# Linear attention as one ladder with tokens on partitions, expert numbers read ahead, a norm moved, and a rational convolution's scaling on ScalarE

**Profile.** One profiled execution on the slowest core, in us unless ns is written; L12 is line 12 of the kernel. 1 busy time (PEld: TensorE's weight loads), 2 busy tenths in 40 slices (PEclk: granted clock), 3 DMA queues, 4 the chain that ended last, 5 costly groups with the idle time before them and its releaser, 6 DMA issues. The chain is left out here.

```text
span 793.4 us, 13082 instructions
## 1 busy us (share of the span) xinstructions
PE 627.2 (79%) x4746; PEld 416.8 (53%) x4746; DVE 513.7 (65%) x1368; ACT 324.5 (41%) x635; POOL 243.7 (31%) x217
## 2 busy tenths in 40 slices
PE   3297656566788788999889899998877876998796
PEld 3175545454577554232238688787432221985453
DVE  1035678656274567878874788747866888744675
ACT  1032201253355564454423555431324369842154
POOL 6611661321230020100115576725110156700320
PEclk9799869788899957899999999969787899999979
DMA  7850443100200002000010000001300010000002
GB/s 210 275 163 9 107 121 95 69 2 2 56 1 1 1 0 72 1 1 0 1 37 7 7 14 14 8 7 26 107 1 1 1 37 0 1 3 1 1 1 54
DMA packets 18944, 30.06 MB, mean 38 GB/s; under 512 B 6466, under 2 KB 15810, under 8 KB 18242
## 3 DMA queue, kind: packets, MB, share of 16 engines
q1 hardware_dynamic: 16322, 19.80, 9.0%
q0 software_dynamic: 2560, 9.44, 3.9%
HBM read 27.25 MB, written 1.05 MB: 36 GB/s over the span
## 5 line engine op out<-in xcount | busy, mean ns | idle before, releaser
L166 POOL TENSOR_TENSOR norm_rstd<-norm_var,minus_half 128x16 f32<-128x16 f32 x16 | 47.1, 2946 | 301.8 <-DVE norm_var L160 301.8
L1311 ACT ACTIVATE m_g<-PS,w_slot 128x512 f32<-128x512 f32 x96 | 60.7, 684 | 70.0 <-PE PS L1364 69.8
L1253 DVE TENSOR_TENSOR m_gw<-m_g,PS 128x512 f32<-128x512 f32 x96 | 61.0, 677 | 16.3 <-ACT m_g L1311 8.4
L1364 PE MATMUL PS<-m_xT,w_slot 64*128 64x512 f32 x192 | 65.6, 666 | 4.2 <-ACT m_g L1311 4.1
L1388 PE MATMUL PS<-m_gw,w_slot 128*64 128x512 f32 x192 | 57.0, 663 | 1.2 <-DVE m_gw L1253 1.2
L106 PE MATMUL PS<-w_base 128*128 128x128 f32 x342 | 50.0, 299 | 2.9 <-PEq L2770 1.6
L106 PEld LDWEIGHTS PS<-w_base 128*128 128x128 f32 x342 | 42.9, 154 | 10.3 <-issue 7.9
L267 PE MATMUL PS<-w_base,tok_windows 128*128 128x128 f32 x128 | 21.4, 330 | 27.8 <-DMA tok_windows<-in_emb,tok_ids 14.1
L328 DVE COPY tok_windowsT<-PS 128x512 f32<-128x512 f32 x16 | 11.1, 691 | 42.6 <-PE PS L267 21.6
L1372 PE MATMUL PS<-m_gT,m_sel 48*128 48x512 bf16 x96 | 24.0, 412 | 16.8 <-DVE m_gw L1253 12.3
L2156 ACT COPY rat_xf<-PS 64x512 f32<-64x512 f32 x32 | 33.4, 1043 | 5.4 <-PE PS L2209 5.0
(11 more groups left out here) (339 smaller groups left out, 1597.9 us busy)
## 6 DMA issues: line engine op xcount, KB each, us to landing
rff_routed<-in_routed SPq DMA_DIRECT2D x64, 129.0 KB, 2.1
w_slot<-in_w_rat SPq DMA_DIRECT2D x1, 1525.0 KB, 11.9
w_slot<-in_w_win SPq DMA_DIRECT2D x1, 1378.5 KB, 6.2
w_slot<-in_w_m SPq DMA_DIRECT2D x1, 1329.0 KB, 5.7
w_slot<-in_w_early SPq DMA_DIRECT2D x1, 1092.0 KB
rat_inv<-in_rat_taps SPq DMA_DIRECT2D x1, 1024.0 KB, 7.5
rat_hf<-in_rat_taps SPq DMA_DIRECT2D x1, 1024.0 KB, 7.9
out<-H SPq DMA_DIRECT2D x8, 128.0 KB, 2.2
```

What stands on the lines that cost most here:

```text
L166: nc.gpsimd.tensor_tensor(N.rstd[:], N.var[:], C.minus_half[:], ALU.pow).then_inc(S["norm_rstd"], 1)
L1253: nc.vector.tensor_tensor(gw[:, i % 2, half, :], g[:, i % 2, half, :], gate_bank[half], ALU.mult)\
L1311: nc.scalar.activation(g[:, i % 2, half, :], hid_bank[(n - 1) % 3], ACT.Gelu, bias=b1[:, s:s + 1])\
L1364: nc.tensor.matmul(hid_bank[n % 3], w1[lane(half), s, :], pair_of(xT, pair)[lane(half)], start=True, stop=True).then_inc(S["hid_ps"], 1)
```

**Old kernel.**

- time, median of 3 (lowest to highest): 798.19 us (795.15 to 806.88)
- the profiled execution: its time, its span: 795.64 us, 793.4 us
- TensorE busy / weight loads: 627.2 us (79%) / 416.8 us
- VectorE busy: 513.7 us (65%)
- ScalarE busy: 324.5 us (41%)
- GpSimd busy: 243.7 us (31%)
- mean granted TensorE clock: 0.891

**Computes.**

```python
def _layernorm(x, axis=-1, eps=1e-05):
    m = jnp.mean(x, axis=axis, keepdims=True)
    v = jnp.var(x, axis=axis, keepdims=True)
    return (x - m) / jnp.sqrt(v + eps)

# linear attention, 8 heads of 8
q = jax.nn.elu(q) + 1.0
k = jax.nn.elu(k) + 1.0
k_sum = k.sum(axis=2)
D_inv = 1.0 / jnp.maximum(jnp.einsum('bhnd,bhd->bhn', q, k_sum), 1e-06)
context = jnp.einsum('bhnd,bhne->bhde', k, v)
attn = jnp.einsum('bhnd,bhde->bhne', q, context) * D_inv[..., None]
out = jnp.einsum('bnc,oc->bno', attn.transpose(0, 2, 1, 3).reshape(B, N, C), Wproj) + bproj

# routed feed-forward: each segment of 64 tokens has one of 16 experts
h = jax.nn.relu(flat @ Wi.T + bi)
for l in range(n_layers):
    shared = (jnp.einsum('nd,shd->snh', h, Ws[l]) + bs[l][:, None, :]).mean(axis=0)
    # routed: h @ Wr[l, e].T + br[l, e] of the segment's expert e
    h = jax.nn.relu(shared + routed + h)
out = h @ Wo.T + bo

# rational convolution: response from numerator and denominator taps, applied in frequency
H_trunc = jnp.fft.rfft(b, n=Lx, axis=-1) / jnp.fft.rfft(a, n=Lx, axis=-1)
h_trunc = jnp.fft.irfft(H_trunc, n=Lx, axis=-1)
H_tf = h0.astype(H_causal.dtype) + jnp.fft.rfft(h_trunc, n=2 * Lx, axis=-1)[0]
X = jnp.fft.rfft(x, n=2 * Lx, axis=-2)
y = jnp.fft.irfft(jnp.einsum('bli,ijl->blj', X, H_tf), axis=-2)[..., :Lx, :]
```

**Modification.** Linear attention: one ladder over all eight chunks on each engine replaces the rounds. Attention's products come out with tokens on partitions: the context tile has 144 columns (128 and one column of key sums for each of 16 parts) instead of 256, and the 32 denominators of a token are inverted instead of 256 copies. Its result is then transposed by TensorE and copied by ScalarE before the projection. The norm of the second four chunks is scaled on ScalarE, in four instructions per chunk, and its statistics are taken early. GpSimd adds the shared expert to all eight chunks in this stage. The first 48 expert numbers are read into registers during the token convolution, so that 32 of the 48 loads of this stage need no read of their own. Routed stage: the norm of the second round, and that of the next stage, move behind the second layer's additions and into the second round. Rational convolution: centring moves ahead of the loop and scaling to ScalarE; the input is copied in pairs of chunks, two adjacent elements per write instead of one; TensorE takes the slices and chunks two by two.

```diff
@@ token_convolution, sync @@
             C.load(sp, "gate")
+            C.experts.read_routes(sp, 6 * SEGS)
...
@@ linear_attention @@
+        v1 = sb("v1", [P, W, U, WIDE])
+        cm = sb("cm", [P, W, WIDE])
+        den = sb("den", [P, W, U, PARTS_OF])
+        inv = sb("inv", [P, W, U, PARTS_OF])
+        a = sb("a", [P, W, U, P])
         aT = sb("aT", [P, W, U, P])
         block = ctx.enter_context(nc.Block())
         hx = lambda it: (lambda w: groups(chunk_of(H, it, w)))
+        attended = lambda w: PS[w][:, 0, 0:U * WIDE].rearrange("p (u n) -> p u n", u=U)
...
@@ linear_attention, gpsimd @@
-            for c in range(CHUNKS // 2):
+            for c in range(CHUNKS - 1):
                 C.experts.add_shared(pool, nc.gpsimd.tensor_tensor, c)
                 C.experts.add_bias(nc, C, c)
-            norm_rstd(nc, pool, S, C, N, 1)
-            for c in range(CHUNKS // 2, CHUNKS // 2 + 1):
-                C.experts.add_shared(pool, nc.gpsimd.tensor_tensor, c)
-                C.experts.add_bias(nc, C, c)
+                if c == 0:
+                    norm_rstd(nc, pool, S, C, N, 1)
             prepare_next_rstd(nc, pool, C)
+            C.experts.add_shared(pool, nc.gpsimd.tensor_tensor, CHUNKS - 1)
+            C.experts.add_bias(nc, C, CHUNKS - 1)
...
@@ linear_attention, vector @@
+            def mask_context(c):
+                w = c % W
+                v.wait_ge(S["ctx_ps"], c + 1)
+                nc.vector.tensor_tensor(cm[:, w], PS[w][:, 1, 0:WIDE], C["lin_mask"], ALU.mult).then_inc(S["cm"], 1)
+            def divide(c):
+                w = c % W
+                v.wait_ge(S["attn_ps"], c + 1)
+                nc.vector.tensor_scalar(den[:, w], attended(w)[:, :, P:], 1e-6, None, ALU.max).then_inc(S["den"], 1)
+                v.wait_ge(S["den"], c + 1)
+                nc.vector.reciprocal(inv[:, w], den[:, w]).then_inc(S["inv"], 1)
+                v.wait_ge(S["inv"], c + 1)
+                nc.vector.tensor_tensor(a[:, w].rearrange("p u (h d) -> p u h d", d=8),
+                                        attended(w)[:, :, 0:P].rearrange("p u (h d) -> p u h d", d=8),
+                                        bcast(inv[:, w], 3, 8), ALU.mult).then_inc(S["a"], 1)
...
+            def then(n):
+                if n == 27:
+                    norm_stats(nc, v, S, hx(1), N, 1)
+                if n == 53:
+                    norm_centre(nc, v, S, hx(1), N, xc)
+                if n == 164:
+                    v.wait_ge(S["h_new"], W)
+                    v.wait_ge(S["normed"], CHUNKS)
+                    prepare_next(nc, v, H, C, True, False)
+                if n == 252:
+                    prepare_next(nc, v, H, C, False, True)
...
-            def bound(it, w):
-                v.wait_ge(S["attn_ps"], it * W + w + 1)
-                nc.vector.tensor_scalar(num[:, w], PS[w][:, 0, U * P:2 * U * P], 1e-6, None, ALU.max)\
-                    .then_inc(S["den"], 1)
-            def invert(it, w):
-                v.wait_ge(S["den"], it * W + w + 1)
-                nc.vector.reciprocal(inv[:, w], num[:, w]).then_inc(S["inv"], 1)
-            def divide(it, w):
-                v.wait_ge(S["inv"], it * W + w + 1)
-                nc.vector.tensor_tensor(aT[:, w].rearrange("p u q -> p (u q)"), PS[w][:, 0, 0:U * P], inv[:, w],
-                                        ALU.mult).then_inc(S["aT"], 1)
...
-            stages = [(5, add_bias), (5, add_output), (4, bound), (4, invert), (4, divide), (3, mask_context),
-                      (2, elu), (1, negative_parts)]
...
+            ladder([(34, mask_context), (14, negative_parts), (75, add_output), (22, elu), (54, divide)], 28, then)
...
@@ linear_attention, scalar @@
+            def copy_aT(c):
+                w = c % W
+                act.wait_ge(S["aT_ps"], c + 1)
+                nc.scalar.copy(aT[:, w].rearrange("p u q -> p (u q)"), PS[w][:, 1, 0:U * P]).then_inc(S["aT"], 1)
+            def normalise(c):
+                if c >= W:
+                    return
+                act.wait_ge(S["norm_centred"], W + c + 1)
+                act.wait_ge(S["norm_rstd"], 2)
+                act.wait_ge(S["xT_ps"], c + 1)
+                for g in range(G4):
+                    at = c * G4 + g
+                    ins = nc.scalar.activation(xn[:, c, g], xc[:, c, g], ACT.Identity, scale=N.rstd[:, at:at + 1])
+                ins.then_inc(S["normed"], 1)
+            ladder([(3, copy_xT), (62, copy_aT), (17, copy_v), (19, exponentials), (78, normalise)], 28)
...
@@ linear_attention, tensor @@
-                    ins = nc.tensor.matmul(PS[w][:, 1, 0:2 * P], qk[:, w, 1, u * P:(u + 1) * P],
-                                           v1[:, w, u].rearrange("p a n -> p (a n)"), start=(u == 0),
-                                           stop=(u == U - 1))
+                    ins = nc.tensor.matmul(PS[w][:, 1, 0:WIDE], qk[:, w, 1, u * P:(u + 1) * P], v1[:, w, u],
+                                           start=(u == 0), stop=(u == U - 1))
...
-            def attention(it, w):
-                pe.wait_ge(S["cm"], it * W + w + 1)
-                for a in range(2):
-                    ins = nc.tensor.matmul(PS[w][:, 0, a * U * P:(a + 1) * U * P], cm[:, w, a, :], qk[:, w, 0, :],
-                                           start=True, stop=True)
+            def attention(c):
+                w = c % W
+                pe.wait_ge(S["cm"], c + 1)
+                for u in range(U):
+                    ins = nc.tensor.matmul(attended(w)[:, u], qk[:, w, 0, u * P:(u + 1) * P], cm[:, w], start=True,
+                                           stop=True)
                 ins.then_inc(S["attn_ps"], 1)
-            def project(it, w):
-                pe.wait_ge(S["aT"], it * W + w + 1)
+            def turn_attended(c):
+                w = c % W
+                pe.wait_ge(S["a"], c + 1)
+                for u in range(U):
+                    ins = nc.tensor.transpose(PS[w][:, 1, u * P:(u + 1) * P], a[:, w, u, :], ident)
+                ins.then_inc(S["aT_ps"], 1)
...
-            stages = [(5, project), (4, attention), (3, context), (1, queries_keys_values), (0, turn_x)]
-            staircase(pe, stages, 6)
+            ladder([(0, turn_x), (30, context), (60, turn_attended), (8, queries_keys), (15, values), (73, project),
+                    (46, attention)], 28)
...
@@ Experts @@
+    def expert_of(self, sp, at):
+        return sp.value_load(self.route[0:1, at:at + 1], min_val=0, max_val=EXPERTS - 1)
+    def read_routes(self, sp, count):
+        sp.wait_ge(self.route_loaded, 16)
+        for at in range(count):
+            self.routes[at] = self.expert_of(sp, at)
...
@@ Experts.load @@
-                e = sp.value_load(self.route[0:1, at:at + 1], min_val=0, max_val=EXPERTS - 1)
+                e = self.routes.pop(at) if at in self.routes else self.expert_of(sp, at)
...
@@ routed_ffn, gpsimd @@
-            for c in range(CHUNKS // 2 + 1, CHUNKS):
-                pool.wait_ge(C.experts.loaded[c], 16 * SEGS)
-                C.experts.add_bias(nc, C, c)
-            C.experts.add_shared(pool, nc.gpsimd.tensor_tensor, CHUNKS // 2 + 1)
...
@@ routed_ffn, vector @@
-            for c in range(CHUNKS // 2 + 2, CHUNKS):
-                C.experts.add_shared(v, nc.vector.tensor_tensor, c)
...
-                    if l == 0 and ahead:
-                        normalise(it + 1)
-                    elif l == 0:
-                        prepare_next(nc, v, H, C, True, True)
...
+            add_biases(0, 0)
+            add_biases(0, 1)
+            normalise(1)
+            add_outputs(0)
+            v.wait_ge(S["h_new"], W)
+            prepare_next(nc, v, H, C, True, False)
+            next_x = lambda w: groups(chunk_of(H, 0, w))
+            norm_centre(nc, v, C.next_norm.S, next_x, C.next_norm, xc)
+            add_biases(1, 0)
+            norm_scale(nc, v, C.next_norm.S, C.next_norm, xc, xn, 0)
+            add_biases(1, 1)
+            add_outputs(1)
+            v.wait_ge(S["h_new"], CHUNKS)
...
@@ rational_convolution, vector @@
-            def normalise(c):
-                w = c - W
-                at = slice(w * G4, (w + 1) * G4)
-                v.wait_ge(S["xf_ps"], w + 1)
-                nc.vector.tensor_tensor(xc[:, w], x_of(c), bcast(N.mean[:, at], 2, D), ALU.subtract)\
-                    .then_inc(S["norm_centred"], 1)
-                v.wait_ge(S["norm_centred"], c + 1)
-                v.wait_ge(S["norm_rstd"], 2)
-                nc.vector.tensor_tensor(xn[:, w], xc[:, w], bcast(N.rstd[:, at], 2, D), ALU.mult)\
-                    .then_inc(S["normed"], 1)
             norm_stats(nc, v, S, lambda w: x_of(W + w), N, 1)
+            norm_centre(nc, v, S, lambda w: x_of(W + w), N, xc)
             for s in range(STEPS):
                 products(s)
-                if 1 <= s < 1 + W:
...
@@ rational_convolution, scalar @@
+            def normalise(c):
+                w = c - W
+                act.wait_ge(S["norm_centred"], c + 1)
```

(181 more changed lines are left out.)

41 lines of the change are left out of this document (8 added, 33 removed).

**Estimate beforehand.** Three stages on the path shorten, since each block waits for all engines; VectorE was taken to bound linear attention. 798 - 17 - 6 - 5 = 770 us, put at 771 for seams, range 759 to 785.

**Outcome.** Run time went down by 3.0%.

The changed kernel took 775.84 us, median of 10 runs (774.37 to 776.96), against 798.64 us for the kernel before, median of 10 (794.98 to 806.88). The ratio is 0.970 with a 95% interval of 0.967 to 0.974, so 22.8 us or 3.0% faster. The profiled execution took 776.98 us with a span of 774.9 us. It lies just above the ten runs, at a granted clock of 0.875, the lowest that a run of this kernel showed (the highest was 0.888); the one profiled before lies at the lower end of its own ten. The two spans therefore differ by only 18.5 us.

The account below looks back on a forecast made before the run.

Parts of the forecast that it names:

- The largest term: Linear attention: 70.9 us should fall to 52 to 54 us, a gain of 17 us.
- the narrow reciprocal: Linear attention, VectorE: inverting 32 columns instead of 256 cuts the eight reciprocals from 14.0 us to some 3 us.
- 11 us for the first chunk: Linear attention: the first chunk's share of the forecast 52 to 54 us.
- 6 us of norm work: Linear attention: norm work in between the chunks, counted within the forecast 52 to 54 us.
- The 5 us per chunk: Linear attention: each of the seven chunks after the first takes about 5 us, as chunks overlap.
- The routed stage: 6 us forecast: Routed stage: moving the norm partly fills ScalarE's 7.63 us waits, gaining 3 us in each of two rounds, 6 in all.
- The rational convolution: 5 us forecast: Rational convolution: if writing pairs makes ScalarE's 1.06 us copies clearly cheaper, VectorE and GpSimd become the limit; gain 5 us.
- The other reading: Rational convolution, single-copies experiment: moving the norm off VectorE made the gain, so single copies give 777 to 778 us.
- the added scaling: Rational convolution: if pairs do not make copies cheaper, scaling moved to ScalarE lengthens the part by 4 us.
- The early reading of expert numbers: Linear attention: expert loads, 1.11 us each, with fewer reads between them still end before the stage; no gain counted.

**Why the prediction was right.**

The forecast was 771 us, in a range of 759 to 785, from gains of 17 us in linear attention, 6 us in the routed stage and 5 us in the rational convolution. The kernel took 775.84 us, and all three stages became shorter, by the mechanisms that were named. The largest term was 6 us too large, and the range was wide enough for it.

- **Main cause: the narrow reciprocal.** Linear attention was said to be bound by eight reciprocals of 256 columns (14.0 us) on VectorE, with TensorE idle for 22.9 us before its projections; with 32 columns they were to take some 3 us, and took 2.8. With the old function put back the kernel took 786.72 us, so this stage carries 10.9 us of the gain. With the reciprocal alone put back to 256 columns, in the new ladder, the kernel took 788.60 us and the stage 75.2 us instead of 61.8. The narrow denominators, which tokens on partitions make possible, are therefore the whole of that gain, and the ladder without them, in this order, gains nothing.

- **The mis-sized term: 17 us forecast for linear attention, 10.9 us measured.** The forecast had 11 us for the first chunk, about 5 us for each of seven more, and 6 us of norm work, 52 us or a little more; from the first transpose to the last addition the stage took 60.6 us (80.33 to 140.92). The 5 us per chunk held: undisturbed steps took 4.74 us (the transposes of successive chunks began at 104.63, 109.37 and 114.11 us). The first chunk's output was not complete until 103.0 us, 22.7 us after its start; the other seven took 37.9 us. In the first chunk's time VectorE spent 3.0 us on the second round's statistics and 5.41 us on its centring, which takes 1.42 us when GpSimd is still. Holding GpSimd's additions clear of VectorE's operations on two SBUF tensors brought the stage to 56.8 us and the kernel to 772.82 us; that closes 3 to 5 us of the gap and leaves 55.6 us from the first transpose to the last addition. The rest is, by the trace, mostly TensorE's lower level (1.2 instead of 2.4 GHz): the two steps behind its longest waits for VectorE's norm work took 6.64 and 6.63 us at a granted clock of 0.57 and 0.58, against 4.74 us at 1.00, and with the additions held clear each still took 6.63 us, 3.8 us together. The four value products took 1.06 us in them and 0.61 us elsewhere. No run separates this level from the waits.

- **The routed stage: 6 us forecast, about 6 measured, but as 8 won and 2 given back.** The forecast saw VectorE's norm between the two layers and 7.6 us of waiting in each of two rounds, and counted 3 us per round, since the second round still needs the norm before it can start. With the norm put back there the kernel took 782.49 us, 6.6 us more than the changed kernel. In the changed kernel the two waits fell to 0.30 and 1.31 us, and the second round's start waited longer, as forecast; timeline of the kernel before and of the changed one:

```profile
174.79 1.20 ACT L644 COPY rff_xT<-PS 128x256 f32<-128x256 f32 x4 [0.81 <-PE PS L670]
```

```profile
163.80 1.65 ACT L699 COPY rff_xT<-PS 128x256 f32<-128x256 f32 x4 [5.32 <-PE PS L725]
```

  The stage itself shortened by 7.6 to 8.1 us, more than the forecast. The unchanged batchnorm stage behind it then ran 2 us longer, which the forecast did not see; that the sum agrees is partly luck. The eight products of scores for that stage's second chunk took 3.68 us, where before the change they took 1.99 us; timeline of the kernel before and of the changed one:

```profile
213.13 1.99 PE L958 MATMUL PS<-bna_kT,bna_q 128*128 128x256 f32 x8 [0.22 <-ACT bna_kT L895]
```

```profile
195.74 3.68 PE L1013 MATMUL PS<-bna_kT,bna_q 128*128 128x256 f32 x8 [0.22 <-ACT bna_kT L950]
```

  The first chunk's eight products had taken 2.69 us before and took 2.03 us now, so these eight began 0.66 us earlier in their stage; they ran at TensorE's lower level (granted clock 0.52, before the change 1.00). The stage's length followed the order of the routed stage in each of the eight profiled executions: 98.8 and 98.9 us with the old order, 100.7 to 101.0 us with the new.

- **The rational convolution: 5 us forecast, 4.6 us in its first part.** The forecast hung on copies becoming clearly cheaper by writing two adjacent elements. They fell from 1.06 to 0.55 us each. With single elements put back the copies held 33.1 us again, the part took 36.6 us instead of 31.4, and the kernel 782.15 us. The other reading, that taking the norm from VectorE did it alone, fails with the same number: that part of the change was still in. The forecast also said that, without cheaper copies, the added scaling would lengthen the part by 4 us; with single elements it was 0.6 us longer than before the change (36.0 us). Pairs with the norm left on VectorE were not run. The Trainium skill, "SBUF — State Buffer", section Specifications (TRN2), gives SBUF 16-byte lines and at least two accesses per line for full bandwidth; single float32 elements 256 bytes apart at 1.04 us and pairs at 0.55 us agree with it. The copies' reads from PSUM, which now alternate between two banks, cost nothing that shows: a copy of 128x512 from one bank took 0.58 us in the stage before.

- **The early reading of expert numbers** was counted as nothing, on the ground that the loads end before the stage does. GpSimd waited 0.4 us in all before its eight additions, and the old linear attention with the numbers read ahead took 72.4 us, as without (72.1 us). The new ladder without it was not run. One cost was not foreseen and is not settled: the token convolution, which now holds these reads, took 79.1 us before, and 80.1 to 81.8 us in the seven profiled executions of kernels that have them.

- **What stays open.** The runs of the kernel before spread over 12 us (794.98 to 806.88), those of the changed kernel over 2.6 us. The three parts, measured by putting each back, make 10.9 + 6.6 + 6.3 = 23.8 us, near the 22.8 us of the medians, though the kernel before read 1.5 to 5.4 us more beside those runs than beside the changed kernel. The old kernel's times go with the granted clock of the run (795.83 us at 0.889, 806.00 us at 0.878), while the changed kernel's clock went from 0.875 to 0.888 within its 2.6 us. Why is not shown by any run here.

**What to carry to other kernels.**

When a quantity is the same for many columns, invert it before it is spread: 32 columns in place of 256 took 1.40 us from each chunk's chain, and that carried the stage's gain, even though it cost a transpose and a copy; the reordering around it gained nothing by itself. An engine's free time in a step does not say that an operation on it is free; ask whether it lies between a product and the next one that TensorE takes in order. After work is shifted to GpSimd, list VectorE's operations with two SBUF inputs in the same stretch, since here such an operation was held until a GpSimd addition ended, and freeing the first brought the next one into another addition.

**What the hardware showed unexpectedly.**

- A VectorE instruction with two SBUF inputs beside a GpSimd addition of 4.2 us did not slow down in proportion: it lasted until the addition ended (up to 0.3 us longer), 4.38 us instead of 0.42 for 256 columns, in four profiled executions, and, with GpSimd's second addition held until the centring was done, 3.11 us instead of 0.18 for 16. The kernel before had it too: one centring instruction took 2.08 us, until 0.3 us after an addition ended. In the trace this shows as a long instruction and not as a wait. The Trainium skill, "SBUF — State Buffer", section Who interferes with whom, says that such an instruction contends with a GpSimd instruction that reads SBUF and that the first gets the shared ports for the whole instruction; these collisions agree. Another case does not: beside GpSimd's power of 16 columns (3.02 us), which reads SBUF too, four centring instructions, three of them begun after it, took 1.45 us, hardly more than their 1.42 us alone, and the measurement decides. Timeline of the changed kernel, first part of the rational convolution:

```profile
627.78 1.45 DVE L172 TENSOR_TENSOR norm_xc<-H,norm_mean 128x256 f32<-128x256 f32 x4
627.95 3.02 POOL L166 TENSOR_TENSOR norm_rstd<-norm_var,minus_half 128x16 f32<-128x16 f32 x1 [3.03 <-DVE norm_var L160]
```

- A stage that nobody touched became 2 us longer because the stage ahead of it changed: TensorE's level at its start fell at another product. The same linear attention took 61.8 us at a granted clock of 0.72 and 60.1 us at 0.82 in two executions, so a difference of 2 us in one stage needs the clock beside it before it is put down to an edit.
